# A mixture-of-experts block on eight cores: token-major down products, scaled by the share and added by VectorE, in place of channel-major ones that accumulate in PSUM

## Chip, cores and metric

One Trainium2 chip (trn2), all 8 cores, one launch. The metric is the device time in microseconds of the slowest core. Every core computes 512 of the 4 x 1024 tokens and reads the 1024 of its sequence as keys. Cores don't exchange anything.

## What is computed

The reference, cut:

```python
def attn(x, w_qkv, w_out):                  # B,S,E = 4,1024,128; 16 heads of 8
    qkv = einsum('bse,ef->bsf', x, w_qkv)
    scores = einsum('bhsd,bhtd->bhst', q, k) * scale
    out = einsum('bhst,bhtd->bhsd', softmax(scores), v)
    return einsum('bse,ef->bsf', out, w_out)

def ffn(x, router_w, w13, w2):              # 8 experts, 256 hidden, 2 taken
    probs = softmax(einsum('bsh,eh->bse', x, router_w))
    weights, indices = top_k(probs, 2)
    weights = weights / (weights.sum(-1, keepdims=True) + 1e-6)
    gate, up = split(einsum('bsh,ehi->bsei', x, w13), 2, axis=-1)
    y = einsum('bsei,eih->bseh', silu(gate) * up, w2)
    return (take_along_axis(y, indices) * weights).sum(axis=2)

x = layernorm(x + attn(x, ...))
x = layernorm(x + ffn(x, ...))
```

## The kernel before, in words

**Tiling.** A core's 512 tokens are two groups of `G` = 256, each of `GT` = 2 tiles of 128 tokens. Attention runs first, over (group, pair of heads), then the experts' part. All experts are computed for all tokens, and an expert that a token didn't take has the share 0 there. A step `f` of 16 is (group, expert): `f // 8` is the group, `f % 8` the expert. What stands in a loop under `if f == ...` was placed by hand; each engine has its own instruction stream, and semaphores alone tie them together.

**A step.** TensorE computes the gate and the up product of step `f` (`gate_or_up`, L625) with channels on the partitions and the group's 256 tokens as columns: three f32r passes for each of two channel blocks (L621 to L623), 12 instructions in all, into one of three double banks `psB`. ScalarE takes the silu of the gate half into `silu_sb` (L845). VectorE multiplies it with the up half in place (`up_times`, L1048), and two steps later by the share of each token (`share_times`, L1057) into `hT`, one of six buffers. Four steps after the gate (`DLAG`) TensorE does the down product (`down`, L652): `w2` is stationary, `hT` with 256 tokens streams, in f32, which the trace shows as four instructions (L662). It accumulates over all experts of the group in `psO`. The first down of a group is preceded by two products with an identity (L658, L659) that put the group's `x1` (the residual) into the accumulator.

**Shares.** A token's share must lie along the columns, the same on every partition. VectorE computes it token-major (`share`, L995), TensorE transposes it (`turn_shares`, L595), ScalarE or VectorE copies it, and SyncE's queue writes it to a scratch tensor in HBM and reads it back to all 128 partitions (`spread_shares`, L349), in two pieces.

**End.** The accumulator of group 0 is copied by ScalarE (`copy_y`, L847) and transposed (`turn_y`, L600), then VectorE takes the statistics (L921) and, after the last step, the norm (`norm2`, L1060). The sixteenth down product (`last_down`, L606) is done the other way: the tokens' tile of `hT` is stationary and `w2` streams 128 columns, eight instructions (L614), and four more with the identity (L617) add the transposed sum of the other seven. Statistics, root on GpSimd (L424) and norm read that from PSUM. SyncE stores each group's output (L390).

**Order.** TensorE's stream in step `f` is gate, some attention or routing products of group 1 in the first steps (L579, L586, L592), up, then down of `f - 4`; after the last up product come downs 11 to 15. VectorE's in step `f` is `up_times(f)`, then the norm, ranking and share work of group 1 in steps 1, 3, 5 and 6, and `share_times(f - 2)` (after the share work in step 6). `psM` is a bank of small products with one reader after another (`take_misc`, L527).

Of the kernel before, what the change touches and what calls it, by code (L numbers as in the profile page):

```python
# [18 lines left out]
F32 = mybir.dt.float32  # L19
# [8 lines left out]
P = 128  # L28
# [46 lines left out]
FIRST_SHARES = 2  # L75
# [6 lines left out]
SLAG = 2  # L82
# [79 lines left out]
def post_ln_block(nc, head_rows, xT, xres, w_qkv, w_out, router_t, w13, w2, out):  # L162
    share_scratch = nc.dram_tensor("share_scratch", (GROUPS, NX * GT, P), F32).ap()

    with ExitStack() as ctx:
# [48 lines left out]
        x1_sb = sb("x1_sb", [P, GT, E])  # L214
# [10 lines left out]
        shares = sb("shares", [P, P // GT, GT])  # L225
        shares_sb = sb("shares_sb", [NX * GT, P])
        share_in = sb("share_in", [P, GROUPS, NX, G])
# [10 lines left out]
        yT_sb = sb("yT_sb", [P, G])  # L238
# [6 lines left out]
        psY = [psO[:, g * G:(g + 1) * G] for g in range(GROUPS)]  # L245
        y_turned_in = [[psM[:, t * P:(t + 1) * P] for t in range(GT)], [psB[(STEPS - 3 + t) % BUFFERS][:, 0:P] for t in range(GT)]]
# [27 lines left out]
        gates_ready, shares_turned = sem("gates_ready"), sem("shares_turned")  # L274
        shares_copied, shares_stored = sem("shares_copied"), sem("shares_stored")
        shares_in = [[sem(f"shares_in{g}_{piece}") for piece in range(2)] for g in range(GROUPS)]
        dve_step = sem("dve_step")

        gate_ready, up_ready, silu_done, up_used = sem("gate_ready"), sem("up_ready"), sem("silu_done"), sem("up_used")
        h_done = sem("h_done")  # L280
        y_ready, y_copied, y_turned = sem("y_ready"), sem("y_copied"), sem("y_turned")
# [43 lines left out]
        def _(sp):  # L325
# [23 lines left out]
            def spread_shares(g):  # L349

                sp.wait_ge(shares_copied, g + 1)
                sp.dma_start(share_scratch[g], shares_sb[:, :]).then_inc(shares_stored, 16)
                sp.wait_ge(shares_stored, (g + 1) * 16)
                for piece, (first, last) in enumerate(((0, FIRST_SHARES), (FIRST_SHARES, NX))):
                    row = share_scratch[g:g + 1, first * GT:last * GT, :].rearrange("o r p -> o (r p)")
                    sp.dma_start(share_in[:, g, first:last, :].rearrange("p e t -> p (e t)"),
                                 row.to_broadcast([P, (last - first) * G])).then_inc(shares_in[g][piece], 16)

# [27 lines left out]
            for g in range(GROUPS):  # L386
                spread_shares(g)
            for g in range(GROUPS):
                sp.wait_ge(out_ready, g + 1)
                sp.dma_start(out[:, g * GT * E:(g + 1) * GT * E].rearrange("p (t h) -> p t h", t=GT),  # L390
                             out_sb[:, g, :, :]).then_inc(out_stored, 16)
# [3 lines left out]
        def _(pool):  # L395
# [10 lines left out]
            for e in range(NX):  # L406
                nc.gpsimd.memset(expert[:, e:e + 1], float(e))
            nc.gpsimd.memset(shares[:, :, :], 0.0).then_inc(constants_ready, 1)
# [33 lines left out]
        def _(pe):  # L442
# [139 lines left out]
            def turn_x1(g):  # L582
                take_misc(x1T_ready, g + 1)
                pe.wait_ge(x1_ready, g + 1)
                for t in range(GT):
                    last = nc.tensor.transpose(psM[:, t * P:(t + 1) * P], x1_sb[:, t, :], ident[:, :])  # L586
# [7 lines left out]

            def turn_shares(g):  # L595
                take_misc(shares_copied, g + 1)
                pe.wait_ge(gates_ready, g + 1)
                nc.tensor.transpose(psM[:, 0:P], shares[:, :, :].rearrange("p e t -> p (e t)"), ident[:, :]).then_inc(shares_turned, 1)

            def turn_y():  # L600
                take_misc(out_ready, 1)
                pe.wait_ge(y_copied, 1)
                for t in range(GT):
                    nc.tensor.transpose(y_turned_in[0][t], yT_sb[:, t * P:(t + 1) * P], ident[:, :]).then_inc(y_turned, 1)

            def last_down():  # L606

                f = STEPS - 1
                pe.wait_ge(h_done, f + 1)
                pe.wait_ge(up_used, f)  # L610
                pe.wait_ge(out_copied, PGS)
                for t in range(GT):
                    for blk in range(BLOCKS):
                        nc.tensor.matmul(y_turned_in[1][t], hT[:, f % HBUF, blk, t * P:(t + 1) * P], w2_sb[:, f % NX, blk, :], start=(blk == 0), stop=False)  # L614
                pe.wait_ge(y_copied, 2)
                for t in range(GT):
                    nc.tensor.matmul(y_turned_in[1][t], yT_sb[:, t * P:(t + 1) * P], ident[:, :], start=False, stop=True).then_inc(y_turned, 1)  # L617

# [28 lines left out]
            def up(f):  # L647

                need(pe, up_used, f - BUFFERS + 1)
                gate_or_up(f, 1).then_inc(up_ready, 1)  # L650

            def down(f):  # L652

                g, e = divmod(f, NX)
                y_bank = psY[g]
                if e == 0:
                    need(pe, y_copied, g)
                    nc.tensor.matmul(y_bank, ident_r[:, :], x1T_hi[:, g, :], start=True, stop=False)  # L658
                    nc.tensor.matmul(y_bank, ident_r[:, :], x1T_lo[:, g, :], start=False, stop=False)  # L659
                pe.wait_ge(h_done, f + 1)  # L660
                for blk in range(BLOCKS):
# [488 lines left out]
```

## Time and profile before

| | |
|---|---|
| median of 3 runs | 154.31 us (154.13 to 154.31) |
| the profiled execution's own time | 154.6 us |
| its span, slowest core | 152.8 us |
| spans of the 8 cores | 151.3 to 152.8 us |
| mean granted TensorE clock, as a share of full speed | 0.990 to 0.999 |
| TensorE, VectorE, ScalarE, GpSimd busy | 142.8, 119.9, 99.2, 25.7 us |
| largest shares of the chain that ended last | TensorE 71%, issue 11%, ScalarE 7%, VectorE 5% |

How to read it: one execution was recorded, and all rows come from it and from its slowest core, so sums are compared with its own 154.6 us and not with the median. The span runs from the first to the last instruction; the 1.8 us between it and the time lie around it. TensorE's products are pipelined: a row's duration is longer than the distance from its start to the next one's, and the distance is what counts. "PE" is a matrix product, "PEld" the load of its stationary operand. "L662" is line 662 of the kernel before.

### The profile page before, as it was taken

The page shows a single profiled execution, that of the slowest core. Times are in us where ns is not written, and L with a number is a line of the kernel's source. Part 1 is how long each engine was busy: PE and PEld are TensorE (multiplying, and loading weights), DVE is VectorE, ACT ScalarE, POOL GpSimd, SP SyncE. Part 2 cuts the span into 40 slices and gives each one's busy share as a digit, 9 for nine tenths or more (in the row PEclk, how much of TensorE's full clock was granted, in tenths as well). Part 3 has the DMA queues.
Part 4 walks back from the last instruction along what each step waited for, and adds up shares of the span by engine and source line. Part 5 has one row for each costly group of instructions (what it writes and reads, how often), then busy time and mean ns, then how long its engine had stood idle before and what let it go on. Part 6 is the DMA issues. An engine that isn't in the chain of part 4 may idle for free.

```text
span 152.8 us, 4307 instructions; the slowest of 8 cores (151.3 to 152.8 us)
## 1 busy us (share of the span) xinstructions
PE 142.8 (93%) x1790; PEld 99.8 (65%) x1790; DVE 119.9 (78%) x215; ACT 99.2 (65%) x149; POOL 25.7 (17%) x36
## 2 busy tenths in 40 slices
PE   7969989999999999999999999999999999999960
PEld 5313655655655656655666665577899999999950
DVE  4169999989989989989999999844289886457753
ACT  4356468898898889888888788879643671332100
POOL 7915400330231132030000001010010100001010
PEclk9999999999999999999999999999999999999996
DMA  3652449453252300000000000000060004400011
GB/s 93 175 128 52 106 106 190 121 116 100 28 176 94 106 5 0 5 1 5 0 5 1 4 3 5 0 5 4 2 246 33 2 2 76 199 4 0 0 34 34
DMA packets 6690, 8.64 MB, mean 57 GB/s; under 512 B 1520, under 2 KB 4176, under 8 KB 6672
## 3 DMA queue, kind: packets, MB, share of 16 engines
q1 hardware_dynamic: 5888, 7.99, 19.2%
q10 hardware_dynamic: 784, 0.40, 1.3%
q8 instruction: 14, 0.23, 0.6%
q14 instruction: 4, 0.03, 0.1%
HBM read 6.30 MB, written 0.28 MB: 43 GB/s over the span
## 4 chain that ended last, share of the span: by engine, by line
PE 71%; issue 11%; ACT 7%; DVE 5%; DMA 2%; POOL 1%; POOLq 0%; DVEq 0%
PE psO L519 19%; PE wide L503 11%; PE wide L484 10%; ACT probs L777 5%; PE psO L662 5%; PE wide L621 5%; PE wide L623 4%; PE wide L622 4%; PE psO L446 3%; PE psM L563 2%; DMA KX<-k_parts 2%; DVE maxima L885 2%; PE psM L557 1%; PE psO L452 1%; PE psM L452 1%
## 5 line engine op out<-in xcount | busy, mean ns | idle before, releaser
L885 DVE TENSOR_REDUCE maxima<-wide 128x2 f32<-128x1024 f32 x64 | 77.5, 1222 | 5.5 <-PE wide L484 4.0
L777 ACT ACTIVATE probs<-wide 128x1024 f32<-128x1024 f32 x64 | 65.1, 1022 | 10.5 <-PE wide L503 8.7
L519 PE MATMUL psO<-probs,VX 128*32 128x128 f32 x1024 | 40.4, 278 | 0.0
L484 PE MATMUL wide<-KX,QX 32*128 32x512 f32 x128 | 31.7, 493 | 3.0 <-DVE KX L875 1.3
L519 PEld LDWEIGHTS psO<-probs,VX 128*32 128x32 f32 x1024 | 24.3, 109 | 13.0 <-issue 11.1
L503 PE MATMUL wide<-QX,KX 32*128 32x256 f32 x256 | 31.0, 325 | 0.0
L503 PEld LDWEIGHTS wide<-QX,KX 32*128 32x128 f32 x256 | 18.7, 183 | 10.2 <-issue 8.5
L845 ACT ACTIVATE silu_sb<-wide 128x512 f32<-128x512 f32 x16 | 9.6, 598 | 17.2 <-PE wide L623 17.1
L621 PE MATMUL wide<-x1T_hi,w_hi 128*128 128x256 f32 x64 | 20.6, 322 | 0.0
L484 PEld LDWEIGHTS wide<-KX,QX 32*128 32x128 f32 x128 | 11.8, 181 | 9.9 <-DVE KX L875 3.0
L623 PE MATMUL wide<-x1T_hi,w_lo 128*128 128x256 f32 x64 | 18.1, 283 | 0.0
L622 PE MATMUL wide<-x1T_lo,w_hi 128*128 128x256 f32 x64 | 18.1, 283 | 0.0
L418 POOL TENSOR_TENSOR w_lo<-w_in,w_hi 128x512 fp32r<-128x512 f32 x8 | 10.2, 1276 | 39.7 <-ACT w_hi L771 39.7
L1048 DVE TENSOR_TENSOR silu_sb<-wide,silu_sb 128x512 f32<-128x512 f32 x16 | 10.9, 689 | 7.5 <-PE wide L623 7.5
L662 PE MATMUL psO<-hT,w_sb 128*128 128x256 f32 x60 | 14.9, 379 | 0.0
L424 POOL TENSOR_TENSOR var<-moment,minus_half 128x2 f32<-128x2 f32 x4 | 2.8, 694 | 65.2 <-DVE moment L933 65.2
L621 PEld LDWEIGHTS wide<-x1T_hi,w_hi 128*128 128x128 f32 x64 | 12.2, 190 | 0.9 <-issue 0.6
L622 PEld LDWEIGHTS wide<-x1T_lo,w_hi 128*128 128x128 f32 x64 | 12.2, 191 | 0.2
L623 PEld LDWEIGHTS wide<-x1T_hi,w_lo 128*128 128x128 f32 x64 | 12.2, 190 | 0.0
L662 PEld LDWEIGHTS psO<-hT,w_sb 128*128 128x128 f32 x60 | 10.5, 190 | 1.0
L1057 DVE TENSOR_TENSOR hT<-silu_sb,share_in 128x512 f32<-128x512 f32 x16 | 11.1, 704 | 0.0
L446 PE MATMUL psO<-zero_sb 128*128 128x256 bf16 x26 | 4.8, 352 | 1.1 <-DVE zero_sb L868 1.1
(118 smaller groups left out, 109.8 us busy)
## 6 DMA issues: line engine op xcount, KB each, us to landing
w_in<-w SPq DMA_DIRECT2D x8, 256.0 KB, 3.1
share_in<-share_scratch SPq DMA_DIRECT2D x2, 768.0 KB, 6.6
w_sb<-w SPq DMA_DIRECT2D x8, 128.0 KB, 4.2
KX<-k_parts SPq DMA_DIRECT2D x3, 256.0 KB, 3.7
xT_sb<-xT SPq DMA_DIRECT2D x2, 256.0 KB, 3.1
share_in<-share_scratch SPq DMA_DIRECT2D x2, 256.0 KB, 4.7
QX<-q_parts SPq DMA_DIRECT2D x3, 128.0 KB, 2.4
KX<-k_parts ACTq DMA_DIRECT2D x2, 128.0 KB, 2.5
```

Of the source, the lines that this page charges most:

```text
L418: nc.gpsimd.tensor_tensor(w13_lo[:, e, :], w13_in[:, e % WBUF, :], w13_hi[:, e, :].bitcast(F32), ALU.subtract).then_inc(w_split, 1)
L484: last = nc.tensor.matmul(target[:, head * BANK:(head + 1) * BANK], QX[rows, at, token:token + P], KX[rows, at, half * BANK:(half + 1) * B ...
L503: last = nc.tensor.matmul(target[:, head * BANK + k * G:head * BANK + (k + 1) * G], KX[rows, at, keys], QX[rows, at, g * G:(g + 1) * G], s ...
L519: last = nc.tensor.matmul(psO[at:at + VCOLS, pg % 2 * P:(pg % 2 + 1) * P], VX[:, j * KT + k, 2 * pair + head, :], probs[:, n % PBUF, head ...
L621: nc.tensor.matmul(target, high, high_t, start=True, stop=False)
L622: nc.tensor.matmul(target, high, low_t, start=False, stop=False)
L623: return nc.tensor.matmul(target, low, high_t, start=False, stop=True)
L662: last = nc.tensor.matmul(y_bank, w2_sb[:, e, blk, :], hT[:, f % HBUF, blk, :], start=False, stop=(f in (NX - 1, STEPS - 2) and blk == BLO ...
L777: nc.scalar.activation(probs[:, n % PBUF].rearrange("p h t -> p (h t)"), wide[buffer_of("scores", n)][:, :], ACT.Exp, scale=SCALE).then_in ...
L885: nc.vector.tensor_reduce(maxima[:, pg % 2, half, :, tile], wide[buffer_of("maxima", m)][:, :].rearrange("p (h k) -> p h k", h=2), AX_X, A ...
L1048: nc.vector.tensor_tensor(silu, psB[f % BUFFERS][:, BANK:2 * BANK].rearrange("p (b t) -> p b t", b=BLOCKS), silu, ALU.mult).then_inc(up_us ...
L1057: nc.vector.tensor_tensor(hT[:, f % HBUF], silu_sb[:, f % SILUS], share_in[:, g, e, :].unsqueeze(1).to_broadcast([P, BLOCKS, G]), ALU.mult ...
```

## The change

All 16 downs take the form of the last one: a tile of `hT` is stationary, `w2` streams 128 columns, and the result has tokens on its partitions. It isn't accumulated over experts in PSUM. VectorE scales each of its two tiles by the share, a value per partition now, and adds it to `y_sb` in SBUF (`add_expert`), starting from `x1_sb`, which is kept for both groups. With it go: the transposes, copies, scratch tensor and transfers of the shares, the share product over 512 columns, the identity products, the copies and transposes of `y`. `up_times` writes `hT` itself. A down waits until the former result in its bank is added; downs 0 to 8 use `psO`, then `psM` and `psO` take turns, the last but one uses a half of one of the `psB`, and the last has a tile in each of `psO` and `psM`. On VectorE the two adds of down `f - 4` stand in step `f` in front of the share work and of the ranking of group 1. Group 0's statistics stand in step 12 and its norm in step 14. Constants, semaphores and calls that went with the removed functions are left out below.

```diff
-    share_scratch = nc.dram_tensor("share_scratch", (GROUPS, NX * GT, P), F32).ap()
...
-        x1_sb = sb("x1_sb", [P, GT, E])
+        x1_sb = sb("x1_sb", [P, GROUPS, GT, E])
...
-        shares = sb("shares", [P, P // GT, GT])
-        shares_sb = sb("shares_sb", [NX * GT, P])
-        share_in = sb("share_in", [P, GROUPS, NX, G])
+        shares = sb("shares", [P, GROUPS, NX, GT])
+        y_sb = sb("y_sb", [P, GROUPS, GT, E])
...
-        psY = [psO[:, g * G:(g + 1) * G] for g in range(GROUPS)]
-        y_turned_in = [[psM[:, t * P:(t + 1) * P] for t in range(GT)], [psB[(STEPS - 3 + t) % BUFFERS][:, 0:P] for t in range(GT)]]
+
+        def y_bank(f, t):
+            if f == STEPS - 1:
+                return (psO, psM)[t][:, 0:P]
+            if f == STEPS - 2:
+                return psB[(STEPS - 3) % BUFFERS][:, t * P:(t + 1) * P]
+            return (psM if f > NX and f % 2 == 1 else psO)[:, t * P:(t + 1) * P]
...
-            def spread_shares(g):
-
-                sp.wait_ge(shares_copied, g + 1)
-                sp.dma_start(share_scratch[g], shares_sb[:, :]).then_inc(shares_stored, 16)
-                sp.wait_ge(shares_stored, (g + 1) * 16)
-                for piece, (first, last) in enumerate(((0, FIRST_SHARES), (FIRST_SHARES, NX))):
-                    row = share_scratch[g:g + 1, first * GT:last * GT, :].rearrange("o r p -> o (r p)")
-                    sp.dma_start(share_in[:, g, first:last, :].rearrange("p e t -> p (e t)"),
-                                 row.to_broadcast([P, (last - first) * G])).then_inc(shares_in[g][piece], 16)
...
-            def turn_shares(g):
-                take_misc(shares_copied, g + 1)
-                pe.wait_ge(gates_ready, g + 1)
-                nc.tensor.transpose(psM[:, 0:P], shares[:, :, :].rearrange("p e t -> p (e t)"), ident[:, :]).then_inc(shares_turned, 1)
-
-            def turn_y():
-                take_misc(out_ready, 1)
-                pe.wait_ge(y_copied, 1)
-                for t in range(GT):
-                    nc.tensor.transpose(y_turned_in[0][t], yT_sb[:, t * P:(t + 1) * P], ident[:, :]).then_inc(y_turned, 1)
-
-            def last_down():
-
-                f = STEPS - 1
-                pe.wait_ge(h_done, f + 1)
-                pe.wait_ge(up_used, f)
-                pe.wait_ge(out_copied, PGS)
-                for t in range(GT):
-                    for blk in range(BLOCKS):
-                        nc.tensor.matmul(y_turned_in[1][t], hT[:, f % HBUF, blk, t * P:(t + 1) * P], w2_sb[:, f % NX, blk, :], start=(blk == 0), stop=False)
-                pe.wait_ge(y_copied, 2)
-                for t in range(GT):
-                    nc.tensor.matmul(y_turned_in[1][t], yT_sb[:, t * P:(t + 1) * P], ident[:, :], start=False, stop=True).then_inc(y_turned, 1)
...
-                need(pe, up_used, f - BUFFERS + 1)
+                need(pe, h_done, f - BUFFERS + 1)
                 gate_or_up(f, 1).then_inc(up_ready, 1)
 
             def down(f):
 
-                g, e = divmod(f, NX)
-                y_bank = psY[g]
-                if e == 0:
-                    need(pe, y_copied, g)
-                    nc.tensor.matmul(y_bank, ident_r[:, :], x1T_hi[:, g, :], start=True, stop=False)
-                    nc.tensor.matmul(y_bank, ident_r[:, :], x1T_lo[:, g, :], start=False, stop=False)
+                e = f % NX
+                if f == 0:
+                    pe.wait_ge(out_copied, PGS)
                 pe.wait_ge(h_done, f + 1)
-                for blk in range(BLOCKS):
-                    last = nc.tensor.matmul(y_bank, w2_sb[:, e, blk, :], hT[:, f % HBUF, blk, :], start=False,
-                                            stop=(f in (NX - 1, STEPS - 2) and blk == BLOCKS - 1))
-                last.then_inc(y_ready, 1)
+                if f == NX + 1:
+                    pe.wait_ge(ranked_ready, GROUPS)
+                need(pe, y_added, (f if f <= NX else f - 1) * GT)
+                for t in range(GT):
+                    for blk in range(BLOCKS):
+                        last = nc.tensor.matmul(y_bank(f, t), hT[:, f % HBUF, blk, t * P:(t + 1) * P], w2_sb[:, e, blk, :],
+                                                start=(blk == 0), stop=(blk == BLOCKS - 1))
+                    last.then_inc(y_ready, 1)
...
-            turn_shares(0)
...
-            for f in range(1, STEPS + DLAG - 1):
+            for f in range(1, STEPS + DLAG):
...
-                if f == NX - 1:
-                    turn_shares(1)
-                if f == NX + 5:
-                    turn_y()
-            last_down()
...
-            def copy_shares(g):
-                act.wait_ge(shares_turned, g + 1)
-                need(act, shares_stored, g * 16)
-                nc.scalar.copy(shares_sb[:, :], psM[0:NX * GT, 0:P]).then_inc(shares_copied, 1)
...
-            def copy_y(g):
-                act.wait_ge(y_ready, (g + 1) * NX - g)
-                need(act, y_turned, g * GT)
-                nc.scalar.copy(yT_sb[:, :], psY[g]).then_inc(y_copied, 1)
...
-                need(dve, shares_turned, g)
-                nc.vector.tensor_tensor(shares[:, 0:NX, :].rearrange("p e t -> p t e"), taken[:, :, 0, :], taken[:, :, 1, :],
-                                        ALU.add).then_inc(gates_ready, 1)
+                step(nc.vector.tensor_tensor(shares[:, g].rearrange("p e t -> p t e"), taken[:, :, 0, :], taken[:, :, 1, :], ALU.add))
...
-                silu = silu_sb[:, f % SILUS]
-                nc.vector.tensor_tensor(silu, psB[f % BUFFERS][:, BANK:2 * BANK].rearrange("p (b t) -> p b t", b=BLOCKS), silu, ALU.mult).then_inc(up_used, 1)
-
-            def share_times(f):
+                need(dve, y_ready, (f - HBUF + 1) * GT)
+                nc.vector.tensor_tensor(hT[:, f % HBUF], psB[f % BUFFERS][:, BANK:2 * BANK].rearrange("p (b t) -> p b t", b=BLOCKS),
+                                        silu_sb[:, f % SILUS], ALU.mult).then_inc(h_done, 1)
+
+            def add_expert(f, t):
+
                 g, e = divmod(f, NX)
-                if e in (0, FIRST_SHARES):
-                    dve.wait_ge(shares_in[g][0 if e == 0 else 1], 16)
-                dve.wait_ge(up_used, f + 1)
-
-                need(dve, y_ready, f - HBUF + 1)
-                nc.vector.tensor_tensor(hT[:, f % HBUF], silu_sb[:, f % SILUS], share_in[:, g, e, :].unsqueeze(1).to_broadcast([P, BLOCKS, G]),
-                                        ALU.mult).then_inc(h_done, 1)
+                dve.wait_ge(y_ready, f * GT + t + 1 if f == STEPS - 1 else (f + 1) * GT)
+                if e == 0:
+                    settle()
+                else:
+                    dve.wait_ge(y_added, (f - 1) * GT + t + 1)
+                former = x1_sb if e == 0 else y_sb
+                nc.vector.scalar_tensor_tensor(out=y_sb[:, g, t, :], in0=y_bank(f, t), scalar=shares[:, g, e, t:t + 1],
+                                               in1=former[:, g, t, :], op0=ALU.mult, op1=ALU.add).then_inc(y_added, 1)
...
-                dve.wait_ge(y_turned, (g + 1) * GT)
                 for t in range(GT):
                     n = (GROUPS + g) * GT + t
-                    last = nc.vector.tensor_scalar(out_sb[:, g, t, :], y_turned_in[g][t], moment[:, n, 0:1], var[:, 0, n:n + 1],
+                    last = nc.vector.tensor_scalar(out_sb[:, g, t, :], y_sb[:, g, t, :], moment[:, n, 0:1], var[:, 0, n:n + 1],
                                                    ALU.subtract, ALU.mult)
                 last.then_inc(out_ready, 1)
 
             def statistics2(g):
                 for t in range(GT):
-                    dve.wait_ge(y_turned, g * GT + (t + 1 if g else GT))
-                    statistics(GROUPS + g, y_turned_in[g][t], t)
+                    dve.wait_ge(y_added, ((g + 1) * NX - 1) * GT + t + 1)
+                    statistics(GROUPS + g, y_sb[:, g, t, :], t)
...
-            for f in range(STEPS):
-                up_times(f)
+            for f in range(STEPS + DLAG):
+                if f < STEPS:
+                    up_times(f)
                 if f == 1:
...
+                if f >= DLAG:
+                    for t in range(GT):
+                        add_expert(f - DLAG, t)
                 if f == 6:
                     share(1)
-                if f >= SLAG:
-                    share_times(f - SLAG)
                 if f == 5:
                     rank_logits(1)
                     mark_taken(1)
-                if f == NX + 5:
+                if f == NX + DLAG:
                     statistics2(0)
-            for f in range(STEPS - SLAG, STEPS):
-                share_times(f)
-
-            inverse_root(2)
-            norm2(0)
+                if f == NX + DLAG + 2:
+                    inverse_root(2)
+                    norm2(0)
```

## Rows read from the trace of the kernel before

**Rows 1.** The page: its first line and part 1, busy us (share of span) and instructions.

```profile
span 152.8 us, 4307 instructions; the slowest of 8 cores (151.3 to 152.8 us)
...
PE 142.8 (93%) x1790; PEld 99.8 (65%) x1790; DVE 119.9 (78%) x215; ACT 99.2 (65%) x149; POOL 25.7 (17%) x36
```

**Rows 2.** Stretches: window, length, busy (count) of PE, PEld, DVE, ACT, POOL, clock, DMA share, GB/s.

```profile
128.00:132.00 4.00, 4.00 (x30) 3.78 (x29) 2.37 (x4) 1.02 (x2) 0.00 (x0) 1.00 0.66 219
```

**Rows 3.** TensorE's timeline from 111 us on: start us, us, engine, line, operation, count.

```profile
111.68 0.28 PE L623 MATMUL wide<-x1T_hi,w_lo 128*128 128x256 f32 x1
111.79 0.62 PE L579 MATMUL psM<-wout_sb,attT_sb 128*128 128x128 f32 x4
...
123.63 1.03 PE L662 MATMUL psO<-hT,w_sb 128*128 128x256 f32 x4
...
126.05 1.02 PE L662 MATMUL psO<-hT,w_sb 128*128 128x256 f32 x4
...
130.64 1.03 PE L662 MATMUL psO<-hT,w_sb 128*128 128x256 f32 x4
...
132.94 1.03 PE L662 MATMUL psO<-hT,w_sb 128*128 128x256 f32 x4
...
135.48 1.03 PE L662 MATMUL psO<-hT,w_sb 128*128 128x256 f32 x4
...
137.78 1.03 PE L662 MATMUL psO<-hT,w_sb 128*128 128x256 f32 x4
...
140.30 1.03 PE L662 MATMUL psO<-hT,w_sb 128*128 128x256 f32 x4
...
142.60 3.62 PE L662 MATMUL psO<-hT,w_sb 128*128 128x256 f32 x16
146.05 1.05 PE L614 MATMUL wide<-w_sb,hT 128*128 128x128 f32 x8
146.94 0.61 PE L617 MATMUL wide<-ident,yT_sb 128*128 128x128 f32 x4
```

**Rows 4.** The view by line, of L614: count, duration ns min/median/max, starts.

```profile
L614 PEld LDWEIGHTS wide<-w_sb,hT x8: 190/192/192, 145.8 to 146.7; 128*128 128x128 f32 x8
```

**Rows 5.** The view by line, of L948, L1048 and L1064, from 104 us on.

```profile
L948 DVE TENSOR_TENSOR res_sb<-psM,xres_sb x1: 425/425/425, 112.5 to 112.5; 128x256 f32<-128x256 f32 x1
...
L1048 DVE TENSOR_TENSOR silu_sb<-wide,silu_sb x16: 680/692/693, 110.6 to 142.9; 128x512 f32<-128x512 f32 x16
...
L1064 DVE TENSOR_SCALAR out_sb<-wide,moment,var x2: 399/404/409, 149.8 to 150.1; 128x128 f32<-128x128 f32 x2
```

**Rows 6.** VectorE's timeline from 115 us on.

```profile
115.61 0.15 DVE L940 TENSOR_TENSOR var<-var 128x2 f32<-128x2 f32 x1
...
116.19 0.60 DVE L958 TENSOR_SCALAR x_sb<-res_sb,moment,var 128x128 f32<-128x128 f32 x2
116.70 0.68 DVE L1057 TENSOR_TENSOR hT<-silu_sb,share_in 128x512 f32<-128x512 f32 x1
...
124.44 0.69 DVE L1048 TENSOR_TENSOR silu_sb<-wide,silu_sb 128x512 f32<-128x512 f32 x1
...
130.91 0.69 DVE L1048 TENSOR_TENSOR silu_sb<-wide,silu_sb 128x512 f32<-128x512 f32 x1 [1.01 <-PE wide L623]
131.52 0.68 DVE L1057 TENSOR_TENSOR hT<-silu_sb,share_in 128x512 f32<-128x512 f32 x1
...
147.37 0.52 DVE L921 BATCH_NORM_STATS2 stats<-wide 128x6 f32<-128x128 f32 x2 [0.78 <-PE wide L617]
...
149.76 0.73 DVE L1064 TENSOR_SCALAR out_sb<-wide,moment,var 128x128 f32<-128x128 f32 x2
```

**Rows 7.** The timeline of all engines around 98 us.

```profile
97.84 0.16 DVE L893 TENSOR_REDUCE row_max<-maxima 128x4 f32<-128x8 f32 x1
...
98.14 0.27 PE L557 MATMUL psM<-ident,row_max 128*4 128x128 f32 x1 [0.36 <-DVE row_max L893]
```

**Rows 8.** ScalarE's timeline around 124 us.

```profile
123.81 0.60 ACT L845 ACTIVATE silu_sb<-wide 128x512 f32<-128x512 f32 x1
```

More of the change, by code:

```diff
@@ L74 @@
 NX, NI = 8, 256
-FIRST_SHARES = 2
 TAKEN = 2
@@ L81 @@
 SILUS = 4
-SLAG = 2
 NORMS = 2 * GROUPS * GT
@@ L237, in post_ln_block @@
         hT = sb("hT", [P, HBUF, BLOCKS, G])
-        yT_sb = sb("yT_sb", [P, G])
         wide = [bank(f"wide{i}", 2 * BANK) for i in range(BUFFERS)]
@@ L273, in post_ln_block @@
         logits_ready, shifted_ready, ranked_ready, router_exp = sem("logits_ready"), sem("shifted_ready"), sem("ranked_ready"), sem("router_exp")
-        gates_ready, shares_turned = sem("gates_ready"), sem("shares_turned")
-        shares_copied, shares_stored = sem("shares_copied"), sem("shares_stored")
-        shares_in = [[sem(f"shares_in{g}_{piece}") for piece in range(2)] for g in range(GROUPS)]
         dve_step = sem("dve_step")
-        gate_ready, up_ready, silu_done, up_used = sem("gate_ready"), sem("up_ready"), sem("silu_done"), sem("up_used")
+        gate_ready, up_ready, silu_done = sem("gate_ready"), sem("up_ready"), sem("silu_done")
         h_done = sem("h_done")
-        y_ready, y_copied, y_turned = sem("y_ready"), sem("y_copied"), sem("y_turned")
+        y_ready, y_added = sem("y_ready"), sem("y_added")
         out_ready, out_stored = sem("out_ready"), sem("out_stored")
@@ L386, in _ @@
             for g in range(GROUPS):
-                spread_shares(g)
-            for g in range(GROUPS):
                 sp.wait_ge(out_ready, g + 1)
@@ L406, in _ @@
             for e in range(NX):
-                nc.gpsimd.memset(expert[:, e:e + 1], float(e))
-            nc.gpsimd.memset(shares[:, :, :], 0.0).then_inc(constants_ready, 1)
+                last = nc.gpsimd.memset(expert[:, e:e + 1], float(e))
+            last.then_inc(constants_ready, 1)
             def low_part(i):
@@ L585, in turn_x1 @@
                 for t in range(GT):
-                    last = nc.tensor.transpose(psM[:, t * P:(t + 1) * P], x1_sb[:, t, :], ident[:, :])
+                    last = nc.tensor.transpose(psM[:, t * P:(t + 1) * P], x1_sb[:, g, t, :], ident[:, :])
                 last.then_inc(x1_turned, 1)
@@ L857, in _ @@
                     copy_x1T(1)
-                if f == NX - 1:
-                    copy_shares(1)
                 if f == 6:
                     router_exps(1)
-                if f == NX + 3:
-                    copy_y(0)
-            copy_y(1)
         @block.vector
@@ L954, in norm1 @@
             def norm1(g):
-                need(dve, x1_turned, g)
                 for t in range(GT):
                     n = g * GT + t
-                    last = nc.vector.tensor_scalar(x1_sb[:, t, :], res_sb[:, t, :], moment[:, n, 0:1], var[:, 0, n:n + 1],
+                    last = nc.vector.tensor_scalar(x1_sb[:, g, t, :], res_sb[:, t, :], moment[:, n, 0:1], var[:, 0, n:n + 1],
                                                    ALU.subtract, ALU.mult)
@@ L978, in keep_x1T @@
                 nc.vector.tensor_copy(x1T_hi[:, 0, :], x1T_sb[:, :]).then_inc(x1T_high, 1)
-            def keep_shares():
-                dve.wait_ge(shares_turned, 1)
-                nc.vector.tensor_copy(shares_sb[:, :], psM[0:NX * GT, 0:P]).then_inc(shares_copied, 1)
             def mark_taken(g):
@@ L1040, in _ @@
                     normalize(n // PER_QUAD - 1)
-                if n == AT_SHARES:
-                    keep_shares()
             def up_times(f):
@@ L1111 @@
 LAST_TURN = AT_X1 + 2
-AT_SHARES = AT_X1 + 4
 def kernel(L0_attn_x, L0_attn_w_qkv, L0_attn_w_out, L0_ffn_router_w, L0_ffn_w13, L0_ffn_w2):
```

## The prediction

> **What bounds the kernel now.** I read the page first: TensorE is busy 142.8 of the span's 152.8 us [rows 1]. Every edit lies behind the first gate product, so the stage that counts is the experts' part. There the table of stretches shows TensorE busy in all of 128 to 132 us at full clock (1.00), VectorE in 2.37 of the 4.00 [rows 2]. Next, TensorE's own timeline: an expert step without anything extra lasts 132.94 - 130.64 = 2.30 us [rows 3], and the four instructions of its down product are followed at once by the next gate. So up to the last up product, whose slot ends where the last downs begin at 142.60 [rows 3], what TensorE issues sets the time, and each instruction taken away or added counts in full. From there a different chain sets the end: downs, last adds, statistics, root, norm, store. VectorE's own timeline has the statistics pair starting at 147.37 and the last norm at 149.76 [rows 6].
>
> **TensorE ahead of the last downs.** Removed are things that each lengthened a clean step of 2.30. The step with the shares' transpose is 126.05 - 123.63 = 2.42 [rows 3], so 0.12; there is one such transpose a group, 0.24. The step with the two identity products (residual into the accumulator) is 135.48 - 132.94 = 2.54, so 0.24, and each of the two groups has one: 0.48. The step with y's two transposes is 140.30 - 137.78 = 2.52, so 0.22. In sum 0.94 us go.
>
> Added is the price of the other orientation. Today a down is four instructions of 256 columns; the 16 before the last one take 146.05 - 142.60 = 3.45, or 0.862 a down. Token-major it is eight of 128 columns, which is just what today's last down is: 146.94 - 146.05 = 0.89 for its eight [rows 3], 0.111 each. That is +0.026 a down. The upper bound is the nearest row in which such products stand between f32r ones: the four of the output projection. Their last one ends 0.62 after 111.79, at 112.41; the product before ends at 111.68 + 0.28 = 111.96; so 0.45 for four, 0.90 a down, +0.04 [rows 3]. I take 0.026, since eight in a row are nearer to a down than four; below it I see nothing, as a down can't be cheaper than its two orientations measured. Eleven downs (0 to 10) lie ahead of the last up product: +0.29. The last up product therefore ends 0.94 - 0.29 = 0.65 us earlier, if no new wait arises.
>
> **VectorE's work and the new waits.** The share product of 512 columns goes (0.61 from start to start, as between 130.91 and 131.52 [rows 6]) and two adds of 128 columns come. No row shows such an add. From PSUM a two-tensor operation takes 425 ns at 256 columns and 692 at 512 [rows 5], so 1.04 ns a column and 292 ns at 128. The norm with two per-row operands takes 404 at 128, so 56 ns an operand; the add has one: 350 ns. Consecutive instructions overlap by 0.08 (0.69 long, 0.61 apart), so 0.27 from start to start. Bounds: 292 and 404 ns. Two adds are 0.54, against 0.61 removed: VectorE comes no nearer to being the bound. The Trainium skill speaks against cutting work up so: its page "VectorE: DVE Perf Modes", section "The TRN2 errata", has each instruction pay a fixed cost, and wants tiles of 512 elements or more. By its table two adds would take an estimated 0.52 us. The rows show a fixed part too, 292 - 128 x 1.04 = 159 ns, paid twice now instead of once, and still the pair is no longer than the 512 columns it replaces.
>
> The new wait: a down may not overwrite its bank before the former result is added. From the slot end of the last product to VectorE's start is 147.37 - 147.16 = 0.21 (two of the four slots from 146.94) [rows 3, 6]; then 0.27 + 0.35 for two adds; then 0.14 until a waiting TensorE starts again (a maximum ends at 98.00, its transpose starts at 98.14) [rows 7]. In sum 0.97 us from the end of a down to a start that waits for it. For downs 0 to 8, in one bank, the next down comes 1.44 later (2.30 - 0.86): hidden, with 0.47 to spare. If gate and up weren't there, 0.97 would be bare.
>
> The tightest place is around step 7, where VectorE is behind. The share work of group 1 moves behind the adds of down 2, and the up product 7 is multiplied from 124.44, because ScalarE's silu, behind a table load, ends at 123.81 + 0.60 = 124.41 [rows 6, 8]. Queued behind are the adds of down 3, for which down 4 waits: 124.44 + 0.61 + 0.27 + 0.35 + 0.14 = 125.81, where TensorE arrives at 126.05 - 0.12 + 0.05 = 125.98. Hidden by 0.17; at 404 ns an add still by about 0.1. Group 0's statistics and norm move ahead too, into steps 12 and 14; behind them queue the multiply of 15 and the adds of 11. After the adds of 10 (end of down 10 + 0.75) come the root's steps (116.19 - 115.61 = 0.58) and the norm (116.70 - 116.19 = 0.51 [rows 6]), up to 1.84, then the multiply, up to 2.45; adds 11 can't start before 1.44 + 0.89 + 0.21 = 2.54. Hidden by 0.09. What ScalarE loses (copies of y and shares) and SyncE's spreading of the shares lie beside this and carry nothing: TensorE waited for none of them in these steps. Group 0's store merely starts earlier on an empty queue.
>
> **The tail**, in time after the last up product. Down 11 ends at 0.89, down 12 at 1.78. Down 13 waits for the adds of 11: 0.89 + 0.97 = 1.86, ends 2.75. Down 14 waits for those of 12: 1.78 + 0.97 = 2.75, no loss. Down 15 waits for those of 13: 2.75 + 0.97 = 3.72, where 14 ended at 3.64; it ends at 4.61. Two stalls of 0.08 each. The last add starts at 4.82 and lasts to 5.17; the first statistics follow its start by 0.27, at 5.09, and the pair, 0.52 long, ends at 5.61. Today the pair begins 4.77 after 142.60 and ends at 5.29 [rows 3, 6]. That is +0.32. The final norm then reads SBUF: such a pair takes 0.60 [rows 6] where today's takes 0.73, -0.13. The rest (moments, root on GpSimd, store) stays. Tail: +0.19.
>
> **Sum:** -0.65 + 0.19 = -0.46 us against the profiled execution's 154.6, whose span is 152.8 with 1.8 around it: 154.14. That execution lies 0.3 above the median shown, 154.31, so the forecast for the median is 153.85. About 0.2% (0.31 us) is what a measurement of this kernel tells from no change.
>
> **Rivals.**
> (a) The banks in turn do hide the wait: a handoff 0.09 shorter takes both stalls away, and the sum is -0.62, 153.7. For: I took every handoff whole. Against: 0.97 rests on rows at each link. 0.12.
> (b) The tail pays more: adds of 404 ns, 0.33 apart, and a restart of 0.2 (an estimate, the 0.14 with the load's row not overlapped) make 0.97 into 1.14. Both stalls grow by 0.17, the last add and statistics by 0.1, and eleven downs at 0.90 add 11 x 0.014 = 0.15: -0.46 + 0.34 + 0.1 + 0.15 = +0.13 at worst; near its middle -0.15, 154.15, no change. For: the norm's row is 404. Against: it has one operand more. 0.24.
> (c) Slower: the weight loads are no longer hidden. Each step then has 20 loads for 20 instructions instead of 16 for 16, and those of the down have half as long to cover one. A load lasts 190 ns as a row [rows 4], a slot 111. If the first load of each down, behind a gate or up product, stood bare, a down would take 0.89 + 0.19 = 1.08; twelve of them are +2.3: -0.46 + 2.3, 156.1. If only part stands bare, it decides from 0.065 us a down: twelve of those eat the 0.77 that lie between the forecast and +0.31. The Trainium skill's page "TensorE: Matmul & The Clock Gate", section "Back-to-back issue gap", has load and product together set the spacing; here the four projection products between f32r ones took 0.45, nothing bare [rows 3], and today's last down agrees at 0.111 a product. 0.10.
> (d) A wait inside the steps: VectorE stands in line for a down's result while share work or the multiply of up queues behind it. Price: step 7's 0.17 overrun by as much, the 0.09 ahead of the tail too: -0.46 + 0.2 = -0.26, no change. 0.08.
>
> **Chances.** The forecast's own case 0.46, (a) 0.12, (b) 0.24, (c) 0.10, (d) 0.08. Of the forecast's own case, 0.42 lies beyond 0.2%, 0.04 within; (a) is all faster; (b) is faster in 0.04, the same in 0.15, slower in 0.05; (c) slower; (d) same in 0.07, 0.01 slower. Faster 0.58, same 0.26, slower 0.16. The range goes from (a) with a little scatter, 153.5, over (b)'s worst end to 154.5, and leaves out (c).
>
> **What would show it.** In the changed profile: clean steps of 2.33 (12 slots of 0.12 and a down of 0.89); no transposes of shares or y, no identity products; the start of the last five downs about 0.65 us earlier relative to the first gate; adds of about 350 ns, 0.27 apart; TensorE waiting for VectorE some 0.08 us ahead of downs 13 and 15 only; the last statistics about 0.3 later after the last up product. Steps over 2.4 would prove (c); TensorE idle before downs 3 to 5, (d); adds over 400 ns or longer stalls, (b). If the last up product isn't about 0.65 earlier, the first half of my sum is wrong.

## The result, and the profile after

The changed kernel takes 154.04 us (median of 19 runs), the kernel before 154.44 us in the same comparison (also 19). A few executions of either kernel are slower because the cores of one die show a lower granted clock (one of the 19 here: 162.45 us, down to 0.893), and the ratios below leave these out. The ratio is 0.9967, with a 95% interval from 0.9957 to 0.9976: 0.51 us less, between 0.37 and 0.66. Forecast was -0.46 us, faster by more than 0.2%; the forecast median, 153.85, started from 154.31 for the kernel before, which took 154.44 this time.

The page of the changed kernel: TensorE's busy time falls by 1.2 us although it has 48 instructions more, and VectorE's by 1.2 with 15 more.

```profile
span 152.0 us, 4434 instructions; the slowest of 8 cores (151.2 to 152.0 us)
...
PE 141.6 (93%) x1838; PEld 100.5 (66%) x1838; DVE 118.7 (78%) x230; ACT 98.2 (65%) x146; POOL 25.5 (17%) x35
```

Both profiled executions have 1.8 us around the span. Attention, which the change doesn't touch, took 0.42 us less in this one, by the start of the first gate product (105.91 before, 105.49 after). That is scatter: a second trace of the changed kernel (the first experiment) has it at 106.46. So what the change did is read from that start on. TensorE's timeline of the kernel before has one more row for it:

```profile
105.91 0.39 PE L621 MATMUL wide<-x1T_hi,w_hi 128*128 128x256 f32 x1
```

TensorE's timeline of the changed kernel (L581 is the gate and up product, L623 the down product; the last six lines are downs 11 to 15, the fifteenth in two halves):

```profile
105.49 0.38 PE L581 MATMUL wide<-x1T_hi,w_hi 128*128 128x256 f32 x1
...
122.94 1.05 PE L623 MATMUL psO<-w_sb,hT 128*128 128x128 f32 x8
...
125.25 1.05 PE L623 MATMUL psO<-w_sb,hT 128*128 128x128 f32 x8
...
129.90 1.05 PE L623 MATMUL psO<-w_sb,hT 128*128 128x128 f32 x8
...
132.22 1.05 PE L623 MATMUL psO<-w_sb,hT 128*128 128x128 f32 x8
...
136.85 1.05 PE L623 MATMUL psM<-w_sb,hT 128*128 128x128 f32 x8
...
139.18 1.05 PE L623 MATMUL psO<-w_sb,hT 128*128 128x128 f32 x8
...
141.50 1.05 PE L623 MATMUL psM<-w_sb,hT 128*128 128x128 f32 x8
142.38 1.06 PE L623 MATMUL psO<-w_sb,hT 128*128 128x128 f32 x8
143.34 1.13 PE L623 MATMUL psM<-w_sb,hT 128*128 128x128 f32 x8
144.31 1.06 PE L623 MATMUL wide<-w_sb,hT 128*128 128x128 f32 x8
145.26 0.68 PE L623 MATMUL psO<-w_sb,hT 128*128 128x128 f32 x4
145.78 0.61 PE L623 MATMUL psM<-w_sb,hT 128*128 128x128 f32 x4
```

A clean step (gate, up and down product and nothing else) is 132.22 - 129.90 = 2.32 us where it was 2.30 [rows 3]. From the first gate to the last downs it is 141.50 - 105.49 = 36.01, before 142.60 - 105.91 = 36.69: 0.68 less. Behind that, the starts of the downs are 0.88, 0.96, 0.97 and 0.95 apart. The ends say more, since a product that had to wait is drawn longer (1.13 for eight instead of 1.06): 143.44, 144.47, 145.37 and 146.39, so 1.03, 0.90 and 1.02 apart. Down 13 lost 0.14 and down 15 lost 0.13; down 14 nothing.

VectorE's timeline of the changed kernel (L979 is the multiply of up, L991 an add, L861 the statistics, L997 the last norm):

```profile
123.72 0.69 DVE L979 TENSOR_TENSOR hT<-wide,silu_sb 128x512 f32<-128x512 f32 x1
124.33 0.60 DVE L991 SCALAR_TENSOR_TENSOR y_sb<-psO,shares,y_sb 128x128 f32<-128x128 f32 x2
...
127.83 0.69 DVE L979 TENSOR_TENSOR hT<-wide,silu_sb 128x512 f32<-128x512 f32 x1 [0.88 <-ACT silu_sb L795]
128.67 0.61 DVE L991 SCALAR_TENSOR_TENSOR y_sb<-psO,shares,y_sb 128x128 f32<-128x128 f32 x2
...
141.89 0.68 DVE L979 TENSOR_TENSOR hT<-wide,silu_sb 128x512 f32<-128x512 f32 x1
142.59 0.61 DVE L991 SCALAR_TENSOR_TENSOR y_sb<-psM,shares,y_sb 128x128 f32<-128x128 f32 x2
143.48 0.61 DVE L991 SCALAR_TENSOR_TENSOR y_sb<-psO,shares,y_sb 128x128 f32<-128x128 f32 x2 [0.28 <-PE psO L623]
144.51 0.61 DVE L991 SCALAR_TENSOR_TENSOR y_sb<-psM,shares,y_sb 128x128 f32<-128x128 f32 x2 [0.42 <-PE psM L623]
145.41 0.61 DVE L991 SCALAR_TENSOR_TENSOR y_sb<-wide,shares,y_sb 128x128 f32<-128x128 f32 x2 [0.29 <-PE wide L623]
145.99 0.35 DVE L991 SCALAR_TENSOR_TENSOR y_sb<-psO,shares,y_sb 128x128 f32<-128x128 f32 x1
146.43 0.35 DVE L991 SCALAR_TENSOR_TENSOR y_sb<-psM,shares,y_sb 128x128 f32<-128x128 f32 x1
146.70 0.48 DVE L861 BATCH_NORM_STATS2 stats<-y_sb 128x6 f32<-128x128 f32 x2
...
149.05 0.60 DVE L997 TENSOR_SCALAR out_sb<-y_sb,moment,var 128x128 f32<-128x128 f32 x2
```

An add takes 0.35, a pair 0.61, so the second starts 0.26 after the first. The statistics end at 147.18, which is 5.68 after the last up product; before it was 5.29 [rows 3, 6]. The last norm takes 0.60 instead of 0.73. It ends at 149.65, 44.16 after the first gate, where it was 150.49 - 105.91 = 44.58: 0.42 us less by the trace, of which -0.68 lie ahead of the last downs and +0.26 behind.

### The profile page after: what moved, and what is told of

It is laid out like the page before. It is cut to its first block, busy times and chain, and to the rows that moved or that the text cites. A ratio compares the mean times of both kernels' runs of the same rounds, so it can differ in the third digit from the quotient of the medians.

```text
span 152.0 us, 4434 instructions; the slowest of 8 cores (151.2 to 152.0 us)
## 1 busy us (share of the span) xinstructions
PE 141.6 (93%) x1838; PEld 100.5 (66%) x1838; DVE 118.7 (78%) x230; ACT 98.2 (65%) x146; POOL 25.5 (17%) x35
## 4 chain that ended last, share of the span: by engine, by line
PE 70%; issue 12%; ACT 8%; DVE 5%; DMA 2%; POOL 1%; POOLq 0%; DVEq 0%
PE psO L504 19%; PE wide L488 11%; PE wide L469 10%; ACT probs L732 5%; PE psO L623 5%; PE wide L581 5%; PE wide L582 4%; PE wide L583 4%; PE psO L431 3%; PE psM L548 2%; DMA KX<-k_parts 2%; DVE maxima L825 2%; PE psM L542 1%; PE psO L437 1%; DVE KX L815 1%
## 5 line engine op out<-in xcount | busy, mean ns | idle before, releaser
L581 PE MATMUL wide<-x1T_hi,w_hi 128*128 128x256 f32 x64 | 19.7, 307 | 0.0
L979 DVE TENSOR_TENSOR hT<-wide,silu_sb 128x512 f32<-128x512 f32 x16 | 10.9, 688 | 6.3 <-ACT silu_sb L795 5.0
L581 PEld LDWEIGHTS wide<-x1T_hi,w_hi 128*128 128x128 f32 x64 | 12.2, 190 | 0.6 <-issue 0.6
L623 PE MATMUL psO<-w_sb,hT 128*128 128x128 f32 x92 | 12.3, 275 | 0.0
L623 PEld LDWEIGHTS psO<-w_sb,hT 128*128 128x128 f32 x92 | 11.3, 191 | 0.1
L991 DVE SCALAR_TENSOR_TENSOR y_sb<-psO,shares,y_sb 128x128 f32<-128x128 f32 x19 | 5.8, 345 | 1.1 <-PE psO L623 0.3
```

What stands on the lines that cost most here:

```text
L581: nc.tensor.matmul(target, high, high_t, start=True, stop=False)
L623: last = nc.tensor.matmul(y_bank(f, t), hT[:, f % HBUF, blk, t * P:(t + 1) * P], w2_sb[:, e, blk, :], start=(blk == 0), stop=(blk == BLOCK ...
L979: nc.vector.tensor_tensor(hT[:, f % HBUF], psB[f % BUFFERS][:, BANK:2 * BANK].rearrange("p (b t) -> p b t", b=BLOCKS), silu_sb[:, f % SILU ...
```

## The experiments

My theory: TensorE's slots ahead of the last up product count in full and VectorE is nowhere the bound there; behind it, two handoffs between the engines lie on the path (a handoff: the time from the end of a down to the start of one that waits until VectorE has added the first one's result). Each run changes one thing of the changed kernel; lines that only allocate a tile or a semaphore are left out below. "From the gate" below means from the start of the first gate product in that run's own trace, which takes attention's scatter out; to the last downs (the start of down 11) it is 36.01 in the changed kernel, to the last statistics 146.70 - 105.49 = 41.21.

**The changed kernel again** (no edit).

> The changed kernel itself once more, as the measure for the three others on the same chip. Both theories: a ratio to the kernel before near 0.9967, inside 0.9957 to 0.9976.

154.02 us, ratio 0.9966 (0.9953 to 0.9978). As expected; it is the measure for the next three. In its trace, too, it is 36.00 from the gate (106.46) to down 11 (142.46), and 41.21 to the last statistics (147.67).

**Own banks.** Down 12 stays in `psO`; 13, 14 and 15 go to the four banks of two double banks whose gate and up results are used up.

```diff
 def y_bank(f, t):
     if f == STEPS - 1:
-        return (psO, psM)[t][:, 0:P]
-    if f == STEPS - 2:
-        return psB[(STEPS - 3) % BUFFERS][:, t * P:(t + 1) * P]
+        return psB[(STEPS - 2) % BUFFERS][:, t * BANK:t * BANK + P]
+    if f >= STEPS - 3:
+        at = (f - STEPS + 3) * BANK
+        return psB[(STEPS - 3) % BUFFERS][:, at + t * P:at + (t + 1) * P]
...
-need(pe, y_added, (f if f <= NX else f - 1) * GT)
+need(pe, y_added, (f if f <= NX else min(f - 1, STEPS - 5)) * GT)
```

> The last three downs get a bank each of the double banks that the gate and up products have left, so no down of the tail waits for an add. Theory A (TensorE's two handoffs of 0.14 us ahead of downs 13 and 15 lie on the path): the tail is 0.27 to 0.30 us shorter than the changed kernel's, ratio 0.002 lower (about 0.995), and TensorE's last down starts 0.27 earlier after the last up product. Rival B (VectorE's adds set the tail's pace): last adds at the same distance from the last up product, no change against the changed kernel.

153.80 us, ratio 0.9948 (0.9929 to 0.9966). TensorE's timeline (here the down is L624) has the last downs in one piece:

```profile
106.02 0.38 PE L582 MATMUL wide<-x1T_hi,w_hi 128*128 128x256 f32 x1
...
142.03 1.05 PE L624 MATMUL psM<-w_sb,hT 128*128 128x128 f32 x8
142.92 1.06 PE L624 MATMUL psO<-w_sb,hT 128*128 128x128 f32 x8
143.81 2.84 PE L624 MATMUL wide<-w_sb,hT 128*128 128x128 f32 x24
```

Down 11 starts 36.01 from the gate as before, and downs 13 to 15 follow without a gap (24 instructions in 2.84). The statistics start at 146.96, 40.94 from the gate: 0.27 less than 41.21, the two stalls exactly. So they were on the path, and VectorE wasn't the tail's pace. This version is the fastest here that leaves nothing out, but its interval still overlaps the changed kernel's, so that it is faster than that one rests on the trace.

**Identity products back.** In front of down 0 and down 8, two products with the identity, into `psO`, which the down overwrites.

```diff
+if e == 0:
+    nc.tensor.matmul(psO[:, 0:G], ident_r[:, :], x1T_hi[:, f // NX, :], start=True, stop=False)
+    nc.tensor.matmul(psO[:, 0:G], ident_r[:, :], x1T_lo[:, f // NX, :], start=False, stop=True)
 for t in range(GT):
     for blk in range(BLOCKS):
```

> The two identity products of each group are put back in front of downs 0 and 8; the down that follows overwrites what they wrote. Theory A (ahead of the last up product every TensorE slot counts in full): +0.48 us against the changed kernel, ratio 0.003 higher, about 1.000. Rival C (they stood where TensorE had room, and the gain came from the removed transfers and copies): no change against the changed kernel.

154.55 us, ratio 1.0012 (0.9993 to 1.0031), 0.53 us more than the changed kernel's median. TensorE's timeline (the down is L626) shows one of the two places, 2.56 instead of 2.32:

```profile
132.85 1.05 PE L626 MATMUL psO<-w_sb,hT 128*128 128x128 f32 x8
...
135.41 1.05 PE L626 MATMUL psO<-w_sb,hT 128*128 128x128 f32 x8
```

From the gate (105.90) to down 11 (142.37) it is 36.47, +0.46. So what TensorE no longer issues counts here, and rival C is out. That these four alone come near the change's net gain is a coincidence: the transposes' gain and the costs of the new downs and the tail nearly cancel. The removed transfers and copies were not put back by themselves; against a gain of theirs speaks that the places on TensorE account for the whole stretch, as shown below.

**Channel-major downs.** Downs 0 to 14 with the operands of the kernel before; waits, banks and adds stay. It leaves out that the adds scale and add the result in the right orientation.

```diff
+if f < STEPS - 1:
+    wide_bank = psB[(STEPS - 3) % BUFFERS] if f == STEPS - 2 else psM if f > NX and f % 2 == 1 else psO
+    for blk in range(BLOCKS):
+        last = nc.tensor.matmul(wide_bank[:, 0:G], w2_sb[:, e, blk, :], hT[:, f % HBUF, blk, :],
+                                start=(blk == 0), stop=(blk == BLOCKS - 1))
+    last.then_inc(y_ready, GT)
+    return
```

> Downs 0 to 14 are done as in the kernel before, w2 stationary and 256 tokens streaming, into the same banks with the same waits and adds; the adds then scale and add the transposed product, so this leaves the right orientation out. Theory A (a token-major down costs 0.02 to 0.026 us more): 11 downs ahead of the last up product give back 0.22 to 0.29, the tail up to 0.08 more; ratio 0.002 lower, about 0.995, clean step 2.30 instead of 2.32. Rival D (the doubled weight loads cost more than the slots show): 0.5 us or more.

153.66 us, ratio 0.9946 (0.9929 to 0.9963). TensorE's timeline:

```profile
129.80 1.03 PE L624 MATMUL psO<-hT,w_sb 128*128 128x256 f32 x4
...
132.10 1.03 PE L624 MATMUL psO<-hT,w_sb 128*128 128x256 f32 x4
```

The step is 2.30 again. Down 11 starts at 141.30, 35.76 from the gate at 105.54: 0.25 less, or 0.023 for each of the eleven downs ahead; the statistics start at 146.45, 40.91 from the gate, 0.30 less. That is the whole price of the orientation, with twice as many weight loads. Rival (c) is out.

**One bank.** Every down in `psO`, waiting for the adds of the one before. The adds of down 15 also wait for both of its tiles now; the expectation counts that (0.27).

```diff
 def y_bank(f, t):
...
+    return psO[:, t * P:(t + 1) * P]
...
-need(pe, y_added, (f if f <= NX else f - 1) * GT)
+need(pe, y_added, f * GT)
...
-dve.wait_ge(y_ready, f * GT + t + 1 if f == STEPS - 1 else (f + 1) * GT)
+dve.wait_ge(y_ready, (f + 1) * GT)
```

> All downs use one bank, so each waits for the adds of the one before it. Theory A: in steps with a gate and an up product nothing changes; behind the last up product each of four downs starts a whole handoff after the end of the former, 0.21 + 0.27 + 0.35 + 0.20 = 1.03 us, where the changed kernel loses 0.27 in sum, and the last two adds come 0.27 later: 4 x 1.03 - 0.27 + 0.27 = +4.1 us against the changed kernel, ratio about 1.023. Rival B (VectorE sets the tail anyway): less than +1.

158.07 us, ratio 1.0236 (1.0218 to 1.0255), 0.027 or 4.1 us above the changed kernel's. TensorE's timeline (the down is L619):

```profile
139.39 1.05 PE L619 MATMUL psO<-w_sb,hT 128*128 128x128 f32 x8
...
141.71 1.05 PE L619 MATMUL psO<-w_sb,hT 128*128 128x128 f32 x8
143.56 1.13 PE L619 MATMUL psO<-w_sb,hT 128*128 128x128 f32 x8 [0.79 <-DVE y_sb L987]
145.48 1.13 PE L619 MATMUL psO<-w_sb,hT 128*128 128x128 f32 x8 [0.79 <-DVE y_sb L987]
147.40 1.13 PE L619 MATMUL psO<-w_sb,hT 128*128 128x128 f32 x8 [0.80 <-DVE y_sb L987]
```

The steps up to down 11 are 2.32 as before: with a gate and an up product between, one bank is enough. Behind, a down comes every 1.92 us, its own 0.89 and 1.03 of handoff. The banks in turn are what makes the change pay.

**Share work first.** In step 6, group 1's shares are computed ahead of the adds of down 2, as the share work stood ahead of the share product before.

```diff
+if f == 6:
+    share(1)
 if f >= DLAG:
     for t in range(GT):
         add_expert(f - DLAG, t)
-if f == 6:
-    share(1)
```

> In step 6 group 1's share work stands in front of the adds of down 2 again. Theory A (down 3 waits for those adds, and they have little room): share work from 121.77 to 123.04 of the changed profile, adds done at 123.66, down 3 starts at 123.86 instead of 122.94: +0.9 us, ratio about 1.003. Rival E (the order is worth nothing, since steps 6 and 7 are paced by ScalarE's table loads): no change, 0.997.

155.02 us, ratio 1.0031 (1.0021 to 1.0042), 0.0065 or 1.0 us above the changed kernel's. TensorE's timeline and then VectorE's, around down 3:

```profile
121.14 1.05 PE L623 MATMUL psO<-w_sb,hT 128*128 128x128 f32 x8
124.34 1.13 PE L623 MATMUL psO<-w_sb,hT 128*128 128x128 f32 x8 [0.73 <-DVE y_sb L991]
```

```profile
123.50 0.18 DVE L942 TENSOR_TENSOR shares<-taken 128x16 f32<-128x16 f32 x1
123.60 0.60 DVE L991 SCALAR_TENSOR_TENSOR y_sb<-psO,shares,y_sb 128x128 f32<-128x128 f32 x2
```

Down 3 comes 3.20 after down 2 instead of 2.33, by its start as drawn; to down 11 it is 142.98 - 106.02 = 36.96 from the gate, +0.95. With this order alone the change would be slower than the kernel before.

**An extra product on VectorE**, 512 columns of constants into an unread tile behind each multiply of up.

```diff
+need(dve, spare_done, f)
+wide_ident = ident[:, :].unsqueeze(1).to_broadcast([P, BLOCKS * G // P, P])
+nc.vector.tensor_tensor(spare_sb[:, :, :], wide_ident, wide_ident, ALU.mult).then_inc(spare_done, 1)
```

> VectorE does one more product of 512 columns (on constants, into a tile that nobody reads) after each multiply of up. Theory A (VectorE has room in a clean step, 1.15 of 2.32 us used, but little around steps 6 and 7 and ahead of the tail): clean steps stay at 2.32; TensorE waits about 1.0 us in sum ahead of downs 3 and 4 and about 0.9 ahead of down 13; +1.5 to +2.5 us against the changed kernel. Rival F (VectorE has room everywhere): 0. Rival B (VectorE is the bound of each step): 16 x 0.61 = +9.8.

158.51 us, ratio 1.0262 (1.0244 to 1.0281): 4.5 us above the changed kernel's, where I had said 1.5 to 2.5. TensorE's timeline shows where it waited (down is L625, the transpose of the normed tokens of group 1 is L573):

```profile
115.90 1.05 PE L625 MATMUL psO<-w_sb,hT 128*128 128x128 f32 x8
...
118.12 0.41 PE L573 MATMUL psM<-ident,x_sb 128*128 128x128 f32 x2 [0.46 <-DVE x_sb L899]
119.85 1.13 PE L625 MATMUL psO<-w_sb,hT 128*128 128x128 f32 x8 [0.60 <-DVE y_sb L996]
...
128.18 1.13 PE L625 MATMUL psO<-w_sb,hT 128*128 128x128 f32 x8 [0.43 <-DVE y_sb L996]
130.58 1.05 PE L625 MATMUL psO<-w_sb,hT 128*128 128x128 f32 x8
132.90 1.05 PE L625 MATMUL psO<-w_sb,hT 128*128 128x128 f32 x8
...
147.21 1.13 PE L625 MATMUL psM<-w_sb,hT 128*128 128x128 f32 x8 [0.76 <-DVE y_sb L996]
```

I had named downs 3, 4 and 13 and missed step 5, where VectorE's norm for group 1 and the adds of down 0 were late: from down 0 to down 1 it is 119.85 - 115.90 = 3.95 us, where the changed kernel has 2.55. From the gate (106.08) to the statistics (150.56) it is 44.48, +3.27. The other 1.2 us lie outside the span: 3.0 us around it instead of 1.8. In clean steps the downs are 132.90 - 130.58 = 2.32 apart, so rivals B and F both fall. Two runs looked further.

**The extra product in steps 8 to 11 alone.**

```diff
+if NX <= f < NX + DLAG:
+    need(dve, spare_done, f - NX)
...
```

> The extra 512-column product of VectorE (on constants, result unread) in steps 8 to 11 alone, where nothing but the multiply and the two adds stands. Theory A (VectorE has more than 0.6 us of room in a clean step): clean steps stay at 2.32 us, ratio as the changed kernel's, 0.9967. Rival B (VectorE paces the step): 4 x 0.61 = +2.4 us, ratio 1.012. If the time around the span belongs to what the kernel holds in tiles and semaphores, it is 3.0 us here as with the extra product in all steps, and the ratio is 1.2 us, 0.008, higher.

153.93 us, ratio 0.9976 (0.9965 to 0.9986), which overlaps the changed kernel's. VectorE's timeline and TensorE's:

```profile
130.20 0.69 DVE L981 TENSOR_TENSOR hT<-wide,silu_sb 128x512 f32<-128x512 f32 x1 [0.51 <-ACT silu_sb L797]
130.81 0.68 DVE L986 TENSOR_TENSOR spare_sb<-ident 128x512 f32<-128x512 f32 x1
131.41 0.60 DVE L997 SCALAR_TENSOR_TENSOR y_sb<-psO,shares,y_sb 128x128 f32<-128x128 f32 x2
```

```profile
129.94 1.05 PE L625 MATMUL psO<-w_sb,hT 128*128 128x128 f32 x8
132.26 1.05 PE L625 MATMUL psO<-w_sb,hT 128*128 128x128 f32 x8
```

The step stays at 2.32, and to down 11 it is 141.54 - 105.54 = 36.00 from the gate. In clean steps removing VectorE's share product gained nothing by itself. The time around the span was 1.8 to 2.0 us.

**16 tiny memsets**, and **one memset with its own tile and semaphore**, both where VectorE idles ahead of the last normalization.

```diff
+for i in range(STEPS):
+    nc.vector.memset(spare_sb[:, i:i + 1], 0.0)
```

> 16 memsets of one column on VectorE in the 5 us in which it idles ahead of the last normalization. With the extra product in all steps (246 VectorE instructions) 3.0 us lay around the span, with 215 and 230 it was 1.8. Theory G (the number of instructions on an engine decides): about 3.0 us around the span and +1.2 us, ratio 1.004. Rival H (the extra semaphore or tile decides): 1.8 around the span, ratio 0.997.

```diff
+nc.vector.memset(spare_sb[:, :, :], 0.0).then_inc(spare_done, 1)
```

> One memset of 512 columns in the same idle time of VectorE, into a tile of its own, with a semaphore of its own. Theory G (number of instructions): 1.8 us around the span, ratio 0.997. Rival H (the extra semaphore or tile): about 3.0, ratio 1.004.

The first took 154.12 us, ratio 0.9985 (0.9969 to 1.0001), the second 153.97, ratio 0.9973 (0.9961 to 0.9984). With 246 VectorE instructions the time around the span was 1.8 to 1.9 in eight of ten runs, and 2.65 and 2.84 in two; with the semaphore and the tile it was 1.8 to 1.9 in all seven. Neither alone gives the steady 3.0. What does stays open; the forecast doesn't depend on it, as it was 1.8 before and after the change.

## Why the prediction was right, and which term was off

- **TensorE ahead of the last downs: -0.65 forecast, -0.68 by the trace.** The identity products returned 0.46 when put back (0.48 said). A token-major down costs 0.023 more by the experiment that changes the orientation alone (0.026 said), and the clean step is 2.32 (2.33 said). That one instruction's slot of TensorE is worth its full length here is shown in both directions. The shares' and y's transposes weren't put back by themselves. What remains for them is 0.68 + 0.25 - 0.46 = 0.47 (0.46 said), and the steps that lost one agree: from down 3 to down 4 it is 125.25 - 122.94 = 2.31 where it was 2.42, from down 9 to down 10 139.18 - 136.85 = 2.33 where it was 2.52, each with a down that costs 0.02 more.
- **The add: 350 ns forecast, 340 to 352 measured**, 0.26 from start to start (0.27 said). The Trainium skill's rule on the fixed cost ("VectorE: DVE Perf Modes", "The TRN2 errata") is borne out as far as that an add of 128 columns is mostly fixed cost (at the forecast's 1.04 ns a column, an estimated 133 of its 340 to 352 ns go with the columns). The 0.52 us estimated from its table for two adds is what they take from start to start (2 x 0.26); as drawn the pair lasts 0.61. As a warning it didn't decide, because the two together are no longer than the 512-column product, and because 0.6 us more of VectorE's time in a clean step changed nothing.
- **The handoff: the term that was mis-sized.** I took 0.97 us from the end of a down to a start that waits for it; it is 1.03. From the product's end to VectorE it is 0.21 as said and the adds take 0.61, but a waiting down resumes 0.21 after the last add's end, not 0.14. The 0.14 came from a transpose [rows 7], and I read it at the drawn start. Down 13 is drawn at 143.34, which is 0.14 after 142.59 + 0.61 = 143.20 too; but a down that has waited is drawn 0.07 longer, and its end shows the rest. What the 0.07 consists of no run isolates. So the two stalls were 0.14 and 0.13 instead of 0.08 each. They were at downs 13 and 15 and not at 14, as worked out. The last add starts 4.93 after the last up product instead of 4.82, the pair of statistics takes 0.48 instead of 0.52, and the tail up to their end was +0.39 instead of +0.32.
- **The last norm from SBUF: -0.13**, as said. Tail in all +0.26 (+0.19 said).
- **Step 7: hidden, as said, but the working had luck.** Down 4 comes 2.31 after down 3. The adds of 3 end at 124.33 + 0.60 = 124.93; with 0.21 until TensorE resumes that is 125.14, and down 4 starts at 125.25: 0.11 to spare where 0.17 was said. The forecast let TensorE arrive only 0.07 earlier than before and VectorE's multiply not at all. From the first gate, down 4 came 0.38 earlier (125.25 - 105.49 against 126.05 - 105.91), since the first shares' transpose and the first two identity products were gone too. The multiply came 0.30 earlier (123.72 - 105.49 against 124.44 - 105.91). The two omissions nearly cancel. The order of the blocks matters: with the share work first, 0.95 us are lost at down 3.
- **Steps 12 and 14: hidden, as said.** Behind the norm of group 0 the multiply of 15 starts at 141.89, so VectorE was free at 141.89 + 0.61 = 142.50. The adds of 11 start at 142.59, 0.21 after their down: 0.09 to spare, as worked out.
- **The sum** by the trace is -0.42 where -0.46 was forecast, and the runs give -0.51 with an interval from -0.37 to -0.66. Both figures lie in it. Of the rivals, (a) is what the version with own banks does; (b) was right in the restart alone; (c) and (d) didn't occur.

## What to carry to other kernels

Where one engine issues without a gap, count its slots: what was removed or added there counted in full here, and the others' work was free until a wait reached that engine. Moving an accumulation out of PSUM trades TensorE's slots for a handoff, and the handoff (here 1.03 us with two adds) is free only where enough other products stand between; where they end, give each result a bank of its own. Where a consumer's queue has a second job, put what releases the bound engine first: the same change with two blocks in the other order was 1.0 us slower.

## What was not expected

A kernel can take 1.2 us more outside its span: with the extra product in all steps every run had 2.9 to 3.0 us around the span, where the other kernels had 1.7 to 2.1 in nearly all of theirs. The exceptions are two of ten runs with the tiny memsets (2.65 and 2.84) and two of twelve with the identity products (2.39 and 3.22). Neither the number of VectorE instructions nor one more tile and semaphore explains a surplus in every run; the cause stays open.
